# Copying the keys of a pairwise recurrence into PSUM on ScalarE in place of VectorE

## The chip, the cores and the metric

The kernel runs on one core of a Trainium2 chip. A core has five engines with a queue of instructions each: TensorE (PE, with its weight loads PEld), VectorE (DVE), ScalarE (ACT), GpSimd (POOL) and SyncE (SP), which here only starts transfers. Every engine takes its queue in order and waits at an instruction until the semaphores that it names have reached their values. The metric is the device time of one execution in microseconds, the median of several runs.

## The reference

A layer norm feeds a recurrent block and a feed-forward block with fp4-rounded operands, and the product of both is added to the input. There are 16 sequences of 256 steps, 128 features, 16 heads of 8. The part that matters here is the recurrence over time:

```python
xn = _layernorm(x)
def step(carry, x):                      # one step of time, for all sequences and heads
    vec, St = carry                      # vec (b, 128), St (b, 16, 8, 8)
    u, r, c, ca, sa, qt, kt, vt, at, bt = x
    vp = einsum('bpi,pij->bpj', vec.reshape(b, 64, 2), W_block)
    rot = rotate(vp, ca, sa)
    vec_new = u * rot + r * c
    pred = einsum('bhij,bhi->bhj', St, kt)
    delta = vt - pred
    S_new = at * St + bt * (kt[..., :, None] * delta[..., None, :])
    read = einsum('bhij,bhi->bhj', S_new, qt)
    return (vec_new, S_new), (vec_new, read)
s = (concat([rmsnorm(reads), rmsnorm(vec_states)]) @ W_out + b_out) * sigmoid(og)
g = silu(fp4_linear(silu(fp4_linear(xn, w_gate)) * fp4_linear(xn, w_up), w_down))
out = x + s * g
```

## The kernel before

Time is cut into eight chunks of 32 steps. Each engine runs a block `before`, then a `body` for each chunk 0 to 7, then a block `after`; the body number is called c, the pair number m. A body of VectorE is 16 calls of `pair_step`, each of which takes two steps of time at once. One pair is a chain of VectorE instructions, each of which waits for the one ahead of it: the product MP of state and keys (L1633), its sum (L1640), the difference DT (L1644), the outer product of DT and the prepared keys into PSUM bank D_B (L1648, which raises the semaphore `outer`), two decays of the state S (L1658), and the sum of S (L1669, which raises `state`). Between them stand the instructions of the recurrence of `vec` (VP at L1577 and its sum at L1584), every eighth step a copy VH (L1591), and in each pair at most a few instructions of other work, which a `fill` function lists by pair: products HID of the feed-forward part (`h_mul`), scales of the fp4 rounding (`x_scale`, `h_scale`), the sums R of the reads (`reads_reduce`), and so on. The order of every queue is written out by hand; there is no planner.

The keys of a chunk are prepared by GpSimd in SBUF as KK, four rows for each of 16 pairs. VectorE reads them from the PSUM bank K_B, which holds 8 pairs (KPAIRS). So the bank is filled twice per chunk: for pairs 0 to 7 ahead of pair 0, and for pairs 8 to 15 after the outer product of pair 7, which is the last reader of the first half. `load_keys` (L1599) does it on VectorE and raises `kb`; pairs 0 and 8 wait for `kb` ahead of their MP.

Around the recurrence the other engines work on neighbouring chunks. In body c, TensorE projects chunk c+2 (PJ banks), computes the feed-forward part of chunk c (GATE_B, UP_B) and the outputs of chunks c-1 and c-2. ScalarE moves these results out of PSUM and applies functions: CAND, ZV, ZQ and ZR are such evacuations for chunk c+2, SG is the silu of the gate of chunk c, V and v_s belong to the norm of chunk c-2, RS and rq to the norm of the reads of chunk c-1, GT is the output gate of chunk c+1, HM the offset of the fp4 rounding of HID. Where two functions of ScalarE are not in one table, an ACT_TABLE_LOAD stands between them. GpSimd, in body c, multiplies the states of chunk c-1 with the queries (PQ, L644; VectorE's R at L1489 waits for it), prepares the keys of chunk c+1, and does the fp4 rounding (L598, L604, L606, L635). In body 7 it starts on the reads of chunk 7 itself once 13 pairs are done (`early_odd`, `early_even`), and VectorE sums these in pair 15.

Bodies 3 to 6 have the same order on ScalarE, except that body 6 has no chunk c+2, so that the evacuations for it fall away there. In body 7, ScalarE's part after the feed-forward of chunk 6 reads (L1364 to L1370):

```python
silu_down(prv)
vec_sqrt(prv2)
reads_square(prv)   # waits for VectorE's R of chunk 6, both halves
h_offset(ch)        # HM, for GpSimd's rounding of chunk 7
vec_scale(prv2)
reads_sqrt(prv)
vec_square(prv)
```

Of the kernel before, what the change touches and what calls it, by code (L numbers as in the profile page):

```python
# [13 lines left out]
NM = CT // 2  # L14
# [20 lines left out]
XN1_DONE, XN1_EVAC = 9, 8  # L35
LAGS = {0: 6, 1: 3}
KEYS_SP = 12


def build(nc, hidden, wcols, bcols, conv_rows, conv_cols, wblk, wffn_gate, wffn_up, wffn_down,  # L40
# [5 lines left out]
    with ExitStack() as ctx:  # L46
# [158 lines left out]
        def has(c, d):  # L205
            return c is None or 0 <= c + d < NC
# [660 lines left out]
        def _(act):  # L867
# [108 lines left out]
            def evac_cand(ch):  # L976
                c = num(ch)
                act.wait_ge(s["pj_done"], done(c, "cand"))
                if past(c):
                    act.wait_ge(s["rc_done"], c)  # L980
                a.activation(CAND[:, :], PJ[0 if c == 0 else 1][:, :], ACT.Silu, bias=b_all[:, 2:3]).then_inc(s["pj_evac"], 1)
# [98 lines left out]
            def evac_rotations(ch):  # L1080
# [4 lines left out]
                for f in range(2):  # L1085
                    act.wait_ge(s["pj_done"], done(c, "rot") + f)
                    a.activation(ZR[:, :, f, :], PJ[1 - f if c == 0 else f][:, :].rearrange("q (b t) -> q b t", t=CT), ACT.Copy).then_inc(s["f_evac"], 1)

            def copy_xqt(ch):
                c = num(ch)  # L1090
                act.wait_ge(s["xq_tr"], c + 1)
                if past(NG * c):
                    act.wait_ge(s["gu"], NG * c)
                a.activation(XQT[:, :], T_B[:, :], ACT.Copy).then_inc(s["xqt"], 1)
# [98 lines left out]
            def body(ch, c):  # L1193
# [114 lines left out]
                elif c < NC - 1:  # L1308
                    if c > 1:
                        silu_gate(ch, 0)  # L1310
                    if has(c, 2):
                        copy_xnt(nxt2)
                    for t in range(NG):
                        copy_ht(prv, t)
                    silu_down(prv)
                    silu_gate(ch, 1)
                    x_offset(nxt)
                    if has(c, 2):
                        evac_qkv(nxt2, 0)
                    silu_gate(ch, 2)  # L1320
                    if has(c, 2):
                        evac_qkv(nxt2, 1)
                        evac_ang(nxt2)
                        angle_round(nxt2)
                    silu_gate(ch, 3)
                    if has(c, 2):
                        evac_qkv(nxt2, 2)
                        evac_cand(nxt2)
                    if has(c, -2):
                        vec_square(prv2)  # L1330
                    reads_square(prv)
                    if has(c, 2):
                        sine(nxt2)
                    if has(c, -2):
                        vec_sqrt(prv2)
                    if has(c, 3):
                        ln_moments(nxt3)
                        ln_root(nxt3)
                    reads_sqrt(prv)
                    if has(c, 2):  # L1340
                        squares(nxt2)
                    queries_odd(nxt)
                    h_offset(ch)
                    if has(c, 2):
                        norms_sqrt(nxt2)
                    if has(c, -2):
                        vec_scale(prv2)
                    if has(c, 3):
                        ln_normal(nxt3)
                    copy_xqt(nxt)  # L1350
                    if has(c, 2):
                        evac_gates(nxt2)
                        evac_ab(nxt2)
                        evac_rotations(nxt2)
                    out_gate(nxt)
                else:
                    silu_gate(ch, 0)
                    vec_square(prv2)
                    silu_gate(ch, 1)
                    silu_gate(ch, 2)  # L1360
                    silu_gate(ch, 3)
                    for t in range(NG):
                        copy_ht(prv, t)
                    silu_down(prv)  # L1364
                    vec_sqrt(prv2)
                    reads_square(prv)
                    h_offset(ch)
                    vec_scale(prv2)
                    reads_sqrt(prv)
                    vec_square(prv)  # L1370
                    for t in range(NG):
                        copy_ht(ch, t)
                    silu_down(ch)
                    vec_sqrt(prv)
# [15 lines left out]
        def _(dve):  # L1390
# [220 lines left out]
            def pair_step(ch, m, fill):  # L1611
# [51 lines left out]
                    vec_step(ch, *places[5])  # L1663
                else:
                    vec(5)
                if m == KPAIRS - 1:
                    load_keys(ch, KPAIRS)
                dve.wait_ge(s["decay"], n + 1)
                v.tensor_tensor(S[:, new].rearrange("q h j i -> q (h j i)"), S[:, new].rearrange("q h j i -> q (h j i)"),  # L1669
# [205 lines left out]
            def body(ch, c):  # L1875
                k, p = ch
                if c == 0:
                    dve.wait_ge(s["prep0"], 13)
                else:
                    dve.wait_ge(s["prepb"], PREP * c + PREP - 1)  # L1880
                if past(16 * (c - 1)):
                    dve.wait_ge(vo_st, 16 * (c - 1))
                if c == 0:
                    dve.wait_ge(s["vr_set"], 2)
                load_keys(ch, 0)
                for m in range(NM):
                    pair_step(ch, m, first_fill if c == 0 else last_fill if c == NC - 1 else middle_fill)

# [440 lines left out]
```

## Time and profile before

| what | value |
| --- | --- |
| median of 3 runs | 497.17 us (496.21 to 497.72) |
| profiled execution | 498.96 us |
| its span, first to last instruction | 496.9 us |
| PE busy | 379.5 us, 76% |
| DVE busy | 450.4 us, 91% |
| ACT busy | 272.2 us, 55% |
| POOL busy | 359.9 us, 72% |
| mean granted TensorE clock | 0.797 |
| chain that ended last, by engine | DVE 38%, PE 28%, POOL 12%, ACT 12%, issue 6% |

Busy time is the sum of an engine's instructions. The chain that ended last is followed back from the last instruction, at each step to what released it. VectorE is busy for nine tenths of the span, yet holds only 38% of the chain: in parts of each body it has its work done early and waits at one place, mostly for GpSimd's PQ. Times in the rows below count from the start of the span. In this execution body 3 of VectorE begins at 204, body 4 at 264, body 5 at 318, body 6 at 370 and body 7 at 424 us.

### The profile page before, as it was taken

To read this page: it belongs to the slowest core of one execution; us is meant where nothing else is said; L and a number is where in the kernel's file an instruction comes from. 1 tells how busy PE (TensorE), PEld (TensorE's weight loads), DVE (VectorE), ACT (ScalarE), POOL (GpSimd) and SP (SyncE) were. 2 spreads that over 40 slices of the span, in tenths; PEclk is the share of its full clock that TensorE was granted. 3 is DMA by queue.
4 is the path that set the end of the run, shared out by engine and by line. 5 is a ranking of instruction groups with operands and counts; after the bars stand their busy time and mean duration, and the time that the engine had idled before them with its cause. 6 is when DMAs were issued, how large, how long until landed. Compare 5 with 4: busy or idle time off the path is not lost.

```text
span 496.9 us, 6161 instructions
## 1 busy us (share of the span) xinstructions
PE 379.5 (76%) x1343; PEld 224.6 (45%) x1343; DVE 450.4 (91%) x1700; ACT 272.2 (55%) x560; POOL 359.9 (72%) x288
## 2 busy tenths in 40 slices
PE   5879778778779897777878986898876576585626
PEld 2245335344634356453455545453644253164515
DVE  5889999999994997859999999999999999999984
ACT  4475993884798168834774369534643334033322
POOL 3643539929779947997698959996789759833962
PEclk9988999979996897999957997798759555575665
DMA  5233835231942194086405760474228110301233
GB/s 127 33 73 86 169 69 132 61 52 48 192 92 40 52 208 86 21 169 149 75 0 139 148 125 4 116 151 95 32 48 176 43 22 21 85 1 22 65 84 84
DMA packets 158250, 42.20 MB, mean 85 GB/s; under 512 B 141379, under 2 KB 156163, under 8 KB 158214
## 3 DMA queue, kind: packets, MB, share of 16 engines
q1 hardware_dynamic: 156390, 41.36, 39.2%
q10 hardware_dynamic: 1824, 0.46, 0.5%
q8 instruction: 11, 0.18, 0.2%
q14 instruction: 25, 0.20, 0.1%
HBM read 22.40 MB, written 19.14 MB: 84 GB/s over the span
## 4 chain that ended last, share of the span: by engine, by line
DVE 38%; PE 28%; POOL 12%; ACT 12%; issue 6%; DMA 3%; ACTq 1%; SPq 0%; POOLq 0%; DVEq 0%
PE PJ L1947 7%; DVE R L1489 6%; POOL PQ L644 5%; DVE S L1658 4%; DVE MP L1633 4%; DVE D_B L1640 4%; DVE D_B L1648 4%; DVE VP L1577 3%; PE PJ L1959 3%; DVE D_B L1584 3%; PE GATE_B L1985 2%; PE PJ L1950 2%; DVE S L1669 2%; POOL ZR L722 2%; PE UP_B L2029 2%
## 5 line engine op out<-in xcount | busy, mean ns | idle before, releaser
L1947 PE MATMUL PJ<-XC,w_tap 128*128 128x512 f32 x184 | 91.9, 645 | 5.3 <-ACT XC L952 3.3
L644 POOL TENSOR_TENSOR PQ<-S,Q 128x2048 f32<-128x2048 f32 (+4 forms) x25 | 73.7, 2976 | 4.1 <-DVE S L1669 4.1
L1947 PEld LDWEIGHTS PJ<-XC,w_tap 128*128 128x128 f32 x184 | 37.6, 209 | 50.2 <-issue 45.4
L1658 DVE SCALAR_TENSOR_TENSOR S<-S,GA,D_B 128x64 f32<-128x64 f32 x256 | 59.5, 274 | 0.3
L1577 DVE TENSOR_TENSOR VP<-LB,D_B 128x48 f32<-128x48 f32 x256 | 58.1, 227 | 0.4 <-DMA LB<-z_scratch 0.4
L1633 DVE TENSOR_TENSOR MP<-S,K_B 128x256 f32<-128x256 f32 x128 | 53.6, 419 | 3.7
L1648 DVE TENSOR_TENSOR D_B<-K_B,DT 128x256 f32<-128x256 f32 x128 | 54.1, 423 | 1.2
L1640 DVE TENSOR_REDUCE D_B<-MP 128x32 f32<-128x256 f32 x128 | 53.5, 418 | 0.3
L1584 DVE TENSOR_REDUCE D_B<-VP 128x16 f32<-128x48 f32 x256 | 51.7, 202 | 0.1
L2029 PE MATMUL UP_B<-w_gu,XQT 128*128 128x352 f32 x64 | 30.1, 557 | 27.2 <-DVE HID L1448 24.3
L1489 DVE TENSOR_REDUCE R<-PQ 128x256 f32<-128x2048 f32 (+5 forms) x18 | 38.8, 2158 | 8.5 <-POOL PQ L644 7.2
L598 POOL TENSOR_TENSOR HID<-HID,h_s 128x1408 f32<-128x1408 f32 x8 | 20.7, 2589 | 25.2 <-DVE h_s L1427 25.2
L1950 PE MATMUL PJ<-XC,w_all 128*128 128x512 f32 (+1 forms) x64 | 36.0, 663 | 3.6 <-ACT ZV L974 2.4
L1959 PE MATMUL PJ<-YA,w_rot 128*128 128x512 f32 x32 | 23.6, 878 | 18.5 <-ACT RET L1010 18.5
L1669 DVE TENSOR_TENSOR S<-S,D_B 128x128 f32<-128x128 f32 x128 | 36.5, 285 | 0.3
L604 POOL TENSOR_TENSOR HID<-HM,HID 128x1408 f32<-128x1408 f32 x8 | 25.3, 3164 | 15.6 <-ACT HM L933 15.4
L1101 ACT ACTIVATE SG<-GATE_B 128x352 f32<-128x352 f32 x32 | 14.7, 460 | 36.2 <-PE UP_B L2029 36.1
L2024 PE MATMUL GATE_B<-w_gu,XQT 128*128 128x352 f32 x64 | 29.6, 549 | 6.2 <-ACT SG L1101 4.9
L2029 PEld LDWEIGHTS UP_B<-w_gu,XQT 128*128 128x128 f32 x64 | 12.9, 221 | 41.2 <-DVE HID L1448 32.9
L2059 PE MATMUL O_B<-w_dn,HQT 128*128 128x128 f32 (+1 forms) x192 | 30.2, 301 | 0.0
L2047 PE MATMUL T_B<-ident,HID 128*128 128x128 f32 (+1 forms) x96 | 19.8, 322 | 13.0 <-ACT HQT L1109 9.2
L2009 PE MATMUL T_B<-RS,ident 128*128 128x64 f32 x112 | 19.0, 342 | 12.0 <-ACT RS L1123 7.5
(263 smaller groups left out, 991.5 us busy)
## 6 DMA issues: line engine op xcount, KB each, us to landing
z_scratch<-ZR SPq DMA_DIRECT2D x8, 768.0 KB, 4.6
LB<-z_scratch SPq DMA_DIRECT2D x8, 768.0 KB, 6.2
OC<-reads_scratch SPq DMA_DIRECT2D x16, 256.0 KB, 3.3
qk_scratch<-ZQ SPq DMA_DIRECT2D x7, 512.0 KB, 4.3
LB<-qk_scratch SPq DMA_DIRECT2D x7, 512.0 KB, 4.4
v_scratch<-ZV SPq DMA_DIRECT2D x8, 256.0 KB, 3.3
LB<-v_scratch SPq DMA_DIRECT2D x8, 256.0 KB, 3.4
reads_scratch<-VH SPq DMA_DIRECT2D x8, 256.0 KB, 3.1
```

Source lines behind the costliest of these rows:

```text
L644: g.tensor_tensor(PQ[x][:, m0:m1, :, 0:HD].rearrange("q m (h j) i -> q (m h) j i", j=HD), S[:, slot:slot + n].rearrange("q m h j i -> q (m ...
L1489: ins = v.tensor_reduce(R[:, x, m0:m1, :].rearrange("q m l -> q (m l)"), PQ[x][:, m0:m1, :, :].rearrange("q m l i -> q (m l) i"), AX.X, ADD)
L1577: v.tensor_tensor(VP[:, :, :].rearrange("q (g e) f -> q g e f", e=2), LB[p][:, :, 3:6, t].rearrange("q (g e) f -> q g e f", e=2), bcast(VR ...
L1584: v.tensor_reduce(VR[:, slot, :, 0:2], VP[:, :, :].rearrange("q (g e) f -> q g e f", e=2), AX.X, ADD)\
L1633: v.tensor_tensor(MP[:, :, :, :, :], bcast(S[:, slot], 1, 2), bcast(keys[:, 0:2, :].rearrange("q x (h i) -> q x h i", i=HD), 3, HD), MUL). ...
L1640: v.tensor_reduce(PD.rearrange("q l x -> q x l"), MP[:, :, :, :, :].rearrange("q x h j i -> q x (h j) i"), AX.X, ADD).then_inc(s["pred"], 1)
L1648: v.tensor_tensor(OP.rearrange("q x (h j i) -> q x h j i", j=HD, i=HD), bcast(keys[:, 2:4, :].rearrange("q x (h i) -> q x h i", i=HD), 3, HD),
L1658: ins = v.scalar_tensor_tensor(S[:, new, hl].rearrange("q j i -> q (j i)"), S[:, slot, hl].rearrange("q j i -> q (j i)"), GA[p][:, hl, m:m ...
L1669: v.tensor_tensor(S[:, new].rearrange("q h j i -> q (h j i)"), S[:, new].rearrange("q h j i -> q (h j i)"), OP[:, 1], ADD).then_inc(s["sta ...
L1947: ins = mm(o, w_tap[:, (TAP_OF if c else TAP_OF0)[u], j, :], XC[:, :, j:j + CT], start=(j == 0), stop=(j == TAPS - 1))
L1950: ins = mm(PJ[u % 2][0:w, :].rearrange("q (b t) -> q b t", t=CT), w_all[:, col:col + w], XC[:, :, BACK:], start=True, stop=True)
L2029: mm(UP_B[:, 0:F], XQT[:, t * 128:(t + 1) * 128], w_gu[:, 1, :], start=True, stop=True)\
```

## The change

ScalarE gets a function `load_keys` of its own, which does the same copy with `ACT.Copy` when `outer` has reached the last reader of the bank (and, for the first half, when GpSimd has prepared the keys). VectorE keeps the copies of bodies 0 to 2 and the first one of body 3 (`KEYS_ACT = 3`); nine copies move: the second one of body 3 and both of bodies 4 to 7. In ScalarE's queue the copy for a chunk's first half stands at the end of the body ahead of it, in front of `out_gate`. The copy for the second half stands behind `evac_cand` in bodies 3 to 5, behind `vec_sqrt` in body 6, and behind `h_offset` in body 7, where `h_offset` and `load_keys` also go ahead of `reads_square`.

```diff
+KEYS_ACT = 3
 ...
+            def load_keys(ch, m):
+
+                c, p = num(ch), ch[1]
+                if m == 0:
+                    act.wait_ge(s["prepb"], PREP * c + PREP - 1)
+                act.wait_ge(s["outer"], NM * c + m)
+                a.activation(KB, KK[p][:, m:m + KPAIRS, :, :], ACT.Copy).then_inc(s["kb"], 1)
 ...
                     if has(c, 2):
                         evac_qkv(nxt2, 2)
                         evac_cand(nxt2)
+                        load_keys(ch, KPAIRS)
 ...
                     if has(c, -2):
                         vec_sqrt(prv2)
+                    if not has(c, 2):
+                        load_keys(ch, KPAIRS)
 ...
                         evac_rotations(nxt2)
+                    load_keys(nxt, 0)
                     out_gate(nxt)
 ...
                     silu_down(prv)
                     vec_sqrt(prv2)
+                    h_offset(ch)
+                    load_keys(ch, KPAIRS)
                     reads_square(prv)
-                    h_offset(ch)
 ...
-                if m == KPAIRS - 1:
+                if m == KPAIRS - 1 and c < KEYS_ACT:
                     load_keys(ch, KPAIRS)
 ...
-                load_keys(ch, 0)
+                if c <= KEYS_ACT:
+                    load_keys(ch, 0)
```

ScalarE's queue at the border of bodies 6 and 7, before (XQT is the copy of the rounded input of chunk 7, GT its output gate, SG its first gate):

```order
L1155 ACTIVATE V<-O_B,v_s 128x128 x3
L1094 ACTIVATE XQT<-T_B 128x512 [waits gu,xq_tr]
L1024 ACT_TABLE_LOAD [waits gg]
L1024 ACTIVATE GT<-O_B 128x512 [waits og]
L1101 ACT_TABLE_LOAD [waits hmul]
L1101 ACTIVATE SG<-GATE_B 128x352 [waits gu]
L1143 ACTIVATE V<-OC 128x512 [waits sm,vec_outs_loaded]
```

And now:

```order
L1164 ACTIVATE V<-O_B,v_s 128x128 x3
L1103 ACTIVATE XQT<-T_B 128x512 [waits gu,xq_tr]
L1096 ACTIVATE K_B<-KK 128x512 [waits outer,prepb]
L1025 ACT_TABLE_LOAD [waits gg]
L1025 ACTIVATE GT<-O_B 128x512 [waits og]
L1110 ACT_TABLE_LOAD [waits hmul]
L1110 ACTIVATE SG<-GATE_B 128x352 [waits gu]
```

The copy stands ahead of both table loads and of GT and SG, so these now come after VectorE's last outer product of chunk 6.

ScalarE's queue in the middle of body 7, before (GL is the silu of chunk 6's feed-forward output, HM the offset for chunk 7):

```order
L1116 ACTIVATE GL<-O_B 128x512 [waits gg,dn]
L1148 ACT_TABLE_LOAD
L1148 ACTIVATE v_s<-T_B,eps 128x4 [waits fin_v]
L1123 ACTIVATE RS<-R 128x512 [waits rms_sum,rd_red]
L931 ACTIVATE HM<-HID 128x1408 [waits qhp]
L933 ACTIVATE HM<-HM,eps 128x1408 [waits hoff]
L1155 ACTIVATE V<-O_B,v_s 128x128 [waits vinv]
```

And now:

```order
L1125 ACTIVATE GL<-O_B 128x512 [waits gg,dn]
L1157 ACT_TABLE_LOAD
L1157 ACTIVATE v_s<-T_B,eps 128x4 [waits fin_v]
L932 ACTIVATE HM<-HID 128x1408 [waits qhp]
L934 ACTIVATE HM<-HM,eps 128x1408 [waits hoff]
L1096 ACTIVATE K_B<-KK 128x512 [waits outer]
L1132 ACTIVATE RS<-R 128x512 [waits rms_sum,rd_red]
```

HM no longer stands behind RS, which waits for VectorE's sums; the copy stands between the two.

## Rows read from the trace of the kernel before

**Rows 1.** Groups by line, VectorE: copies; times, busy us, mean ns, idle us before.

```profile
L1599 DVE COPY K_B<-KK 128x512 f32<-128x512 f32 x16 | 11.0, 685 | 0.0
```

**Rows 2.** Chain that ended last, body 4: start us, us, what.

```profile
293.44 0.59 DVE K_B L1599
```

**Rows 3.** Timeline, ScalarE then VectorE, body 3: start, us, instruction, [idle before <-releaser].

```profile
239.60 0.69 ACT L981 ACTIVATE CAND<-PJ,b_all 128x512 f32<-128x512 f32 x1 [0.17 <-PE PJ L1950]
240.19 0.62 ACT L1143 ACTIVATE V<-OC 128x512 f32<-128x512 f32 x1
...
243.50 0.26 ACT L1148 ACTIVATE v_s<-T_B,eps 128x4 f32<-128x4 f32 x1 [0.36 <-PE T_B L2120]
...
240.34 0.41 DVE L1633 TENSOR_TENSOR MP<-S,K_B 128x256 f32<-128x256 f32 x1
```

**Rows 4.** Timeline, ScalarE then VectorE, start of body 4.

```profile
263.77 0.60 ACT L1087 ACTIVATE ZR<-PJ 128x512 f32<-128x512 f32 x1 [1.05 <-PE PJ L1959]
...
264.33 0.42 DVE L1633 TENSOR_TENSOR MP<-S,K_B 128x256 f32<-128x256 f32 x1
...
273.96 2.29 DVE L1489 TENSOR_REDUCE R<-PQ 128x256 f32<-128x2048 f32 x1 [1.11 <-POOL PQ L644]
```

**Rows 5.** Timeline, ScalarE then VectorE, middle of body 4.

```profile
291.90 0.69 ACT L981 ACTIVATE CAND<-PJ,b_all 128x512 f32<-128x512 f32 x1 [0.17 <-PE PJ L1950]
...
292.38 0.43 DVE L1648 TENSOR_TENSOR D_B<-K_B,DT 128x256 f32<-128x256 f32 x1
...
294.34 0.41 DVE L1633 TENSOR_TENSOR MP<-S,K_B 128x256 f32<-128x256 f32 x1
```

**Rows 6.** Timeline, VectorE then GpSimd, start of body 5.

```profile
316.15 0.43 DVE L1648 TENSOR_TENSOR D_B<-K_B,DT 128x256 f32<-128x256 f32 x1
...
318.32 0.42 DVE L1633 TENSOR_TENSOR MP<-S,K_B 128x256 f32<-128x256 f32 x1
...
326.23 2.23 DVE L1489 TENSOR_REDUCE R<-PQ 128x256 f32<-128x2048 f32 x1
...
320.99 4.53 POOL L644 TENSOR_TENSOR PQ<-S,Q 128x2048 f32<-128x2048 f32 x1
```

**Rows 7.** Timeline, ScalarE then VectorE, middle of body 6.

```profile
398.88 0.26 ACT L1148 ACTIVATE v_s<-T_B,eps 128x4 f32<-128x4 f32 x1 [1.84 <-PE T_B L2120]
...
400.28 0.41 DVE L1633 TENSOR_TENSOR MP<-S,K_B 128x256 f32<-128x256 f32 x1
```

**Rows 8.** Timeline of ScalarE, VectorE and TensorE around bodies 3/4 and 6/7; then chain.

```profile
257.34 1.28 ACT L1009 ACT_TABLE_LOAD   x1
258.63 0.69 ACT L1009 ACTIVATE UPD<-PJ,b_all 128x512 f32<-128x512 f32 x1
...
421.35 0.46 ACT L1101 ACTIVATE SG<-GATE_B 128x352 f32<-128x352 f32 x1 [3.74 <-PE UP_B L2029]
...
422.08 0.43 DVE L1648 TENSOR_TENSOR D_B<-K_B,DT 128x256 f32<-128x256 f32 x1
...
421.96 1.51 PE L2024 MATMUL GATE_B<-w_gu,XQT 128*128 128x352 f32 x2 [0.65 <-ACT SG L1101]
...
428.32 1.55 PE UP_B L2029 x2
...
432.02 1.19 PE UP_B L2029 x2
```

**Rows 9.** Timeline, ScalarE, GpSimd, then VectorE, second half of body 7.

```profile
452.49 1.36 ACT L931 ACTIVATE HM<-HID 128x1408 f32<-128x1408 f32 x1
...
455.43 3.16 POOL L604 TENSOR_TENSOR HID<-HM,HID 128x1408 f32<-128x1408 f32 x1 [8.91 <-ACT HM L933]
...
468.21 3.72 POOL L644 TENSOR_TENSOR PQ<-S,Q 128x1664 f32<-128x1664 f32 x1
...
466.71 0.29 DVE L1669 TENSOR_TENSOR S<-S,D_B 128x128 f32<-128x128 f32 x1
...
476.18 2.10 DVE L1489 TENSOR_REDUCE R<-PQ 128x208 f32<-128x1872 f32 x1 [1.31 <-POOL PQ L651]
```

## The prediction

> **What bounds the kernel now.** I read the page's busy times first, then the chain that ended last, then the timeline of each engine around the nine copies that move. VectorE is the busiest engine, and one copy costs it 685 ns without idle time ahead of it [rows 1]. Nine of them are 6.2 us, which would be the gain if VectorE set the end everywhere. The chain says that it does not. Of the nine copies four lie on it, in the middle of body 4, at the start of body 5, in the middle of body 6 and at the start of body 7; the first is shown [rows 2]. In the others VectorE is ahead and gives the time back at the sum R in pair 2 of the next body, where it waits for GpSimd's PQ: 1.11 us in body 4 [rows 4]. So from the middle of body 3 to R of body 4, and likewise in body 5 to R of body 6, the path runs over TensorE, ScalarE and GpSimd. In body 7 the path leaves VectorE at HM, which in ScalarE's queue stands behind RS; GpSimd has been idle for 8.91 us when HM comes, and works without a pause to its PQ at 468.21, for which R at 476.18 waits 1.31 us [rows 9].
>
> **The price of a copy on ScalarE.** No row shows ScalarE writing PSUM. The nearest is V, also 128x512, read from SBUF: 0.62 us, and as it starts 0.59 after the 0.69 of CAND, neighbours overlap by 0.10 [rows 3]. From below stands a 128x352 instruction at 0.46 [rows 8], from above a 128x1408 one at 1.36 [rows 9]. I take 0.62. A hand-off between engines lies between nothing and the 0.15 from the end of SG (421.81) to GATE_B (421.96) [rows 8]; I take 0.05. So the keys are there 0.72 after the outer product ends, if ScalarE is free.
>
> **Body 3, second half (1 copy): +0.16.** ScalarE is late here: it waits for TensorE's projections and is through with CAND only when V would start, at 240.19. The copy takes that place, ends at 240.81, and VectorE's product of pair 8, which now starts at 240.34, starts at 240.86 [rows 3]. VectorE loses 0.5 instead of gaining. Everything behind on ScalarE comes 0.52 later, but v_s waited 0.36 for TensorE, so 0.16 is left, and that is on the path [rows 3].
>
> **Body 4, first half: nothing.** The copy follows ZR, shifted to 263.93, starts at about 264.43 and ends at 265.05. The product starts at 265.1 where it started at 264.33, so VectorE is 0.8 late, but at R it has 1.11 to spare [rows 4]. R moves by the 0.16 alone. If that cover were gone, the 0.8 would count in full.
>
> **Body 4, second half: -0.59.** ScalarE is done with CAND at 292.59, before the outer product ends at 292.81, so it waits. The keys are there at 293.53; without the copy, which takes 0.59 of the chain [rows 2], the product would start at 294.34 less 0.59, which is 293.75 [rows 5]. No wait, 0.22 in hand.
>
> **Body 5, first half: -0.25 of 0.68.** The outer product ends at 316.58, the keys come at 317.30, and the product, at 318.32 now, could start at 317.64 [rows 6]. VectorE would reach R 0.16 - 0.59 - 0.68 = 1.11 earlier. But PQ ends at 325.52 and R starts at 326.23 [rows 6], so if GpSimd does not get earlier, only 0.68 is to be had up to here. Sum so far -0.68.
>
> **Body 5, second half, and body 6, first half: +0.16.** The same order on ScalarE as in bodies 3 and 4, and again GpSimd's PQ ends the wait at R. I take the same sum. So far -0.52.
>
> **Body 6, second half: -0.57.** The copy stands behind v_s, which ends at 399.14. It starts at 399.04, ends at 399.66, keys at 399.71; the product at 400.28 could start at 399.69 [rows 7]. So far -1.09.
>
> **Body 7, first half: -0.20.** Here the new wait has something behind it. The copy holds up the load of a table, GT, a second load and SG until the last outer product of body 6, which ends at 422.51 [rows 8]. Before, they were done while ScalarE waited for TensorE. From that end: hand-off 0.05, copy 0.62, load 1.28, GT 0.62, load 1.28, SG 0.46, hand-off 0.15, GATE_B 1.51 make 5.97, so UP_B can start at 428.48. Now it starts at 428.32, released by HID of pair 1 [rows 8], which gets 0.68 earlier and decides no more. UP_B takes 1.55 after idling but 1.19 right behind a GATE_B [rows 8], so it ends at 429.67 instead of 429.87. Everything up to the fourth gate hangs on that end. The copy's 0.68 shrinks to 0.20. So far -1.29. The cover was ScalarE's idle time; it is used up here, and any further delay counts one for one.
>
> The Trainium skill (ScalarE: Activation LUTs, section What ACT_TABLE_LOAD costs) speaks against this place: it gives about 1.28 us for the load and about 1.38 us of drain, 2.66 us for each switch to another set. The duration agrees with the row; the drain does not show, as UPD starts at 258.63 behind a load that ends at 258.62 [rows 8]. By the page the two switches would cost some 2.76 us more, an estimate, and the whole sum would come to about -0.3.
>
> **Body 7, second half: -0.59, and -1.16 from the changed order.** The copy waits on ScalarE for pair 7 and pays like the one of body 4. HM now starts when GpSimd's product is there, which was at 446.52 at the latest (455.43 less the idle 8.91), rather than at 452.49 [rows 9]. So GpSimd can start its rounding more than 5 us earlier, and is no longer what PQ waits for. What is late next is the state after pair 12: S ends at 467.00, less the 0.59 of the copy 466.41, so PQ starts at 466.46 instead of 468.21 [rows 9]. That is 1.75, of which 0.59 is the copy's. R in pair 15 waited 1.31 for that run [rows 9], and is itself 0.59 earlier, so it follows by 1.75. RS moves behind the copy, some 0.8 later relative to VectorE; its users stand four pairs on, so I cost that at nothing.
>
> **Sum.** +0.16 - 0.59 - 0.25 + 0.16 - 0.57 - 0.20 - 0.59 - 1.16 = -3.04 us. The profiled execution would go from 498.96 to 495.9 (span 496.9 to 493.9). It ran 1.8 over the median of the runs, so I put the forecast on that: 497.17 - 3.04 = 494.1.
>
> **Rivals.**
> A. The changed order in body 7 does not pay, because GpSimd meets another wait between its rounding and PQ, which no row here rules out. For it: the 8.91 of idle time shows only that HM came last. Against: PQ's other condition, the state, is within reach. Then 1.16 is missing: -1.88, 495.3.
> B. The table switches cost more behind the copy than a row shows, a second 1.28 each: UP_B 2.56 later in body 7, -0.48, 496.7. Against it stands UPD right behind its load; for it, that the new order is the first in which two switches stand on the path in a row. The rule cited above comes out near this.
> C. Slower: ScalarE writes PSUM at more than twice my price. With x more per copy, x is lost in full at bodies 3 and 5 (on ScalarE's path), in body 6 and at the start of body 7; in the middle of bodies 4 and 7 the loss is x - 0.22, at the start of body 5 x - 0.34, with GpSimd's limit gone since VectorE is then late. That is 7x - 0.78 on top of -3.47 (the sum without the limit at R). It breaks even at x = 0.61, a copy of 1.23; at 1.5 (x = 0.88) the time is 1.9 up, 499.1. For it: no row of such a write. Against: columns, not the target, set the length of every instruction here, 0.46, 0.62 and 1.36 for 352, 512 and 1408.
> D. ScalarE's wait doesn't release in time, or a delay passes on in bodies 4 to 6, so that only body 7's second half is left: -1.75, and a small loss at body 7's start of 0.5, in all -1.2, 495.9.
>
> **How the numbers follow.** Forecast 0.62, own range 493.0 to 495.2: below, GpSimd moves along in body 5 and VectorE's whole 0.68 counts there, and the runs scatter by 0.75; above, a copy of 0.72 and the same scatter. A 0.14, B 0.08, D 0.10, C 0.06. The range 492.5 to 496.4 leaves out C, half of B and the tails. This kernel's measurement tells 0.3%, 1.5 us, from no change: faster is below 495.7, slower above 498.7. The forecast is faster but for a few in a hundred, A in two cases of three, D in four of ten; B and the rest are the same; C is slower, with a few more for what I do not see. That makes 0.76, 0.18 and 0.06.
>
> **What would show it.** In the profile after: K_B<-KK on ScalarE near 0.62, seven copies on VectorE; pair 8's product waiting half a us in bodies 3 and 5, none in bodies 4 and 7; R still released by PQ in bodies 4 and 6, and now in body 5 too; at the start of body 7 two loads in one piece behind the copy and UP_B released by GATE_B; HM some 5 us ahead of RS, and PQ of the last body released by S, not by GpSimd's own queue. The forecast is wrong if a copy costs over 0.8 us, if pair 8 waits in bodies 4, 6 or 7, or if the last PQ starts as late as now against the state.

## The result and the profile after

The kernel after took 494.51 us in the median (488.17 to 496.44, 20 runs), beside 497.62 for the kernel before on the same chip (494.53 to 500.38, 20 runs). The ratio is 0.989, 95% interval 0.9856 to 0.9923; on the 497.17 us of the prediction that is 491.7 us, faster as forecast, but below the forecast of 494.1 and just below the range's 492.5. The medians lie 3.11 us apart, a ratio of 0.994, which is the forecast's (3.04 us); the 0.989 is that of the means, without the six runs of after that lie more than 1.5% over its fastest one. That matters since the times of after form two groups. With all later runs of it, 8 of 32 lie between 488.17 and 490.64 (median 489.25) and 24 from 493.14 up (median 495.28); none lies between. The first, faster ones are called the lower group here, the others the upper one. Of 89 runs of before, median 497.72, one is below 494.5. So the forecast is nearly right for three runs in four and 5 us off for the fourth. That the median comes out as forecast is in part luck: it depends on which group has more runs. Why a second group appears is the question of the experiments.

The profiled run of after is one of the lower group: 489.07 us, span 487.3. The copies are where the change put them, shown by the groups by line, ScalarE then VectorE (busy us, mean ns, then idle us ahead and its releaser), which answer to [rows 1]:

```profile
L1096 ACT ACTIVATE K_B<-KK 128x512 f32<-128x512 f32 x9 | 5.4, 600 | 17.5 <-DVE D_B L1662 17.5
...
L1613 DVE COPY K_B<-KK 128x512 f32<-128x512 f32 x7 | 4.8, 685 | 0.0
```

A copy costs ScalarE 0.60 us, forecast 0.62. The middle of body 3, ScalarE then VectorE, against [rows 3]:

```profile
236.80 0.69 ACT L982 ACTIVATE CAND<-PJ,b_all 128x512 f32<-128x512 f32 x1 [0.17 <-PE PJ L1965]
237.38 0.59 ACT L1096 ACTIVATE K_B<-KK 128x512 f32<-128x512 f32 x1
...
238.08 0.42 DVE L1647 TENSOR_TENSOR MP<-S,K_B 128x256 f32<-128x256 f32 x1
```

The copy starts as CAND ends and pair 8's product follows it by 0.11 us: here ScalarE was barely late. The start of body 4, against [rows 4]:

```profile
258.35 0.60 ACT L1088 ACTIVATE ZR<-PJ 128x512 f32<-128x512 f32 x1 [1.05 <-PE PJ L1974]
260.42 0.60 ACT L1096 ACTIVATE K_B<-KK 128x512 f32<-128x512 f32 x1 [1.48 <-DVE D_B L1662]
...
261.36 0.42 DVE L1647 TENSOR_TENSOR MP<-S,K_B 128x256 f32<-128x256 f32 x1
...
269.57 2.29 DVE L1503 TENSOR_REDUCE R<-PQ 128x256 f32<-128x2048 f32 x1 [0.22 <-POOL PQ L645]
```

ScalarE is through with ZR 1.48 us before the outer product releases it, VectorE does not wait for its keys, and R waits 0.22 for PQ where it waited 1.11. The start of body 7 (ScalarE, then TensorE), against [rows 8]:

```profile
414.81 0.60 ACT L1096 ACTIVATE K_B<-KK 128x512 f32<-128x512 f32 x1 [10.30 <-DVE D_B L1662]
415.43 1.28 ACT L1025 ACT_TABLE_LOAD   x1
416.73 0.60 ACT L1025 ACTIVATE GT<-O_B 128x512 f32<-128x512 f32 x1
417.34 1.28 ACT L1110 ACT_TABLE_LOAD   x1
418.64 0.46 ACT L1110 ACTIVATE SG<-GATE_B 128x352 f32<-128x352 f32 x1
...
420.55 1.38 PE L2044 MATMUL UP_B<-w_gu,XQT 128*128 128x352 f32 x2
```

Copy, two loads, GT and SG follow without a gap; UP_B starts 5.74 us behind the copy's start (forecast 5.92). The second half of body 7 (ScalarE, GpSimd, VectorE), against [rows 9]:

```profile
438.74 1.37 ACT L932 ACTIVATE HM<-HID 128x1408 f32<-128x1408 f32 x1
...
444.36 0.60 ACT L1096 ACTIVATE K_B<-KK 128x512 f32<-128x512 f32 x1 [2.76 <-DVE D_B L1662]
444.90 0.61 ACT L1132 ACTIVATE RS<-R 128x512 f32<-128x512 f32 x1
...
441.68 3.16 POOL L605 TENSOR_TENSOR HID<-HM,HID 128x1408 f32<-128x1408 f32 x1 [3.10 <-ACT HM L934]
...
458.57 7.38 POOL L645 TENSOR_TENSOR PQ<-S,Q 128x1664 f32<-128x1664 f32 x2 [0.47 <-DVE S L1683]
...
466.53 2.10 DVE L1503 TENSOR_REDUCE R<-PQ 128x208 f32<-128x1872 f32 x1 [0.17 <-POOL PQ L652]
```

HM starts 6 us ahead of RS, PQ is released by the state S and not by GpSimd's own queue, and R's wait is 0.17 instead of 1.31.

### The profile page after: what moved, and what is told of

Read it like the earlier page. It is cut to its first block, busy times and chain, and to the rows that moved or that the text cites. A ratio compares the mean times of both kernels' runs of the same rounds, so it can differ in the third digit from the quotient of the medians.

```text
span 487.3 us, 6165 instructions
## 1 busy us (share of the span) xinstructions
PE 378.0 (78%) x1343; PEld 226.2 (46%) x1343; DVE 446.0 (92%) x1691; ACT 277.9 (57%) x569; POOL 360.1 (74%) x288
## 4 chain that ended last, share of the span: by engine, by line
DVE 37%; POOL 21%; PE 17%; ACT 13%; issue 8%; DMA 3%; ACTq 1%; SPq 0%; POOLq 0%; DVEq 0%
DVE R L1503 6%; POOL PQ L645 6%; DVE S L1672 4%; DVE MP L1647 4%; DVE D_B L1662 4%; PE PJ L1962 4%; DVE D_B L1654 4%; DVE VP L1591 3%; DVE D_B L1598 3%; POOL ZR L723 2%; DVE S L1683 2%; POOL HID L605 2%; POOL HID L607 2%; PE UP_B L2044 2%; DVE HID L1462 2%
## 5 line engine op out<-in xcount | busy, mean ns | idle before, releaser
L1962 PE MATMUL PJ<-XC,w_tap 128*128 128x512 f32 x184 | 87.7, 620 | 5.4 <-ACT XC L953 3.3
L1962 PEld LDWEIGHTS PJ<-XC,w_tap 128*128 128x128 f32 x184 | 35.7, 198 | 47.5 <-issue 42.7
L2044 PE MATMUL UP_B<-w_gu,XQT 128*128 128x352 f32 x64 | 31.7, 583 | 17.6 <-DVE HID L1462 14.6
L2039 PE MATMUL GATE_B<-w_gu,XQT 128*128 128x352 f32 x64 | 31.2, 576 | 11.8 <-ACT SG L1110 10.4
L1974 PE MATMUL PJ<-YA,w_rot 128*128 128x512 f32 x32 | 21.0, 793 | 16.7 <-ACT RET L1011 16.7
L2074 PEld LDWEIGHTS O_B<-w_dn,HQT 128*128 128x128 f32 (+1 forms) x192 | 28.2, 221 | 1.2 <-ACT HQT L1118 1.1
L2044 PEld LDWEIGHTS UP_B<-w_gu,XQT 128*128 128x128 f32 x64 | 14.1, 235 | 31.0 <-DVE HID L1462 21.4
```

The costliest lines, as they stand in the source:

```text
L1962: ins = mm(o, w_tap[:, (TAP_OF if c else TAP_OF0)[u], j, :], XC[:, :, j:j + CT], start=(j == 0), stop=(j == TAPS - 1))
L2044: mm(UP_B[:, 0:F], XQT[:, t * 128:(t + 1) * 128], w_gu[:, 1, :], start=True, stop=True)\
L2074: ins = mm(O_B[:, u * 128:(u + 1) * 128], HQT[u % 2][0:w, n, :], w_dn[0:w, n, :], start=(n == 0), stop=(n == 2))
```

## The two groups

A later profile of the same kernel (494.86 us, span 493.1) fell in the upper group. Its start of body 4, the same four places:

```profile
263.14 0.60 ACT L1088 ACTIVATE ZR<-PJ 128x512 f32<-128x512 f32 x1 [0.86 <-PE PJ L1974]
263.63 0.60 ACT L1096 ACTIVATE K_B<-KK 128x512 f32<-128x512 f32 x1
...
264.36 0.42 DVE L1647 TENSOR_TENSOR MP<-S,K_B 128x256 f32<-128x256 f32 x1 [0.88 <-ACT K_B L1096]
...
273.33 2.29 DVE L1503 TENSOR_REDUCE R<-PQ 128x256 f32<-128x2048 f32 x1 [1.00 <-POOL PQ L645]
```

Here ScalarE is late: the copy stands behind ZR, VectorE waits 0.88 for its keys, and R still waits 1.00 behind that. ZR waits for TensorE's rotation. TensorE in the tail of body 3, first in the run of the lower group, then in that of the upper:

```profile
245.42 3.79 PE L2000 MATMUL GATE_B<-SQ,ident 128*128 128x128 f32 x16 [1.30 <-ACT SQ L1034]
249.14 1.32 PE L2113 MATMUL UP_B<-bout_row,ones_row 1*128 1x512 f32 x2
250.38 1.16 PE L2116 MATMUL UP_B<-w_os,OC 128*128 128x128 f32 x8
251.38 0.60 PE L1988 MATMUL T_B<-ident,XH 128*128 128x128 f32 x4
255.44 2.87 PE L1974 MATMUL PJ<-YA,w_rot 128*128 128x512 f32 x4 [3.46 <-ACT RET L1011]
```

```profile
247.61 3.78 PE L2000 MATMUL GATE_B<-SQ,ident 128*128 128x128 f32 x16 [1.84 <-ACT SQ L1034]
251.32 2.07 PE L2113 MATMUL UP_B<-bout_row,ones_row 1*128 1x512 f32 x2
253.32 2.08 PE L2116 MATMUL UP_B<-w_os,OC 128*128 128x128 f32 x8
255.19 1.06 PE L1988 MATMUL T_B<-ident,XH 128*128 128x128 f32 x4
259.51 3.59 PE L1974 MATMUL PJ<-YA,w_rot 128*128 128x512 f32 x4 [3.26 <-ACT RET L1011]
```

From the start of the sums of squares (L2000) to the rotation (L1974) it is 10.02 us in the one and 11.90 in the other: output projection and transposes of XH take nearly twice as long, at the lower of TensorE's two levels. The granted clock (the number behind POOL's busy time) in stretches of 5 us, lower group, then upper:

```profile
240.00:245.00 5.00, 3.50 (x24) 3.26 (x24) 4.86 (x19) 4.92 (x21) 3.00 (x2) 0.77 0.35 56
245.00:250.00 5.00, 4.58 (x18) 3.98 (x18) 4.90 (x26) 4.31 (x8) 4.67 (x5) 0.54 0.00 0
250.00:255.00 5.00, 1.98 (x14) 1.35 (x12) 4.93 (x24) 4.97 (x12) 4.92 (x2) 1.00 0.00 0
```

```profile
240.00:245.00 5.00, 3.80 (x30) 3.42 (x30) 4.93 (x17) 4.78 (x16) 1.97 (x2) 1.00 0.51 81
245.00:250.00 5.00, 3.16 (x18) 3.00 (x18) 4.90 (x25) 4.94 (x13) 4.84 (x4) 0.57 0.02 3
250.00:255.00 5.00, 5.00 (x17) 3.27 (x17) 4.93 (x23) 3.83 (x11) 4.67 (x4) 0.50 0.00 0
```

In the first the clock fell to 1.2 GHz earlier (0.77 in the first stretch) and was back at 2.4 when the output projection came; in the other it fell later and stayed down. The work is the same in both. The Trainium skill (TensorE: Matmul & The Clock Gate, Part 1: The HAM clock gate) says that the chip's watch on activity is free-running and does not start with the kernel, so that one kernel can meet the change of clock at other instructions from run to run. That fits these two traces; no run here shows it by itself.

The two runs part before the first moved copy, which stands in the middle of body 3. In the tail of body 2 the clock was 1.00 between 200 and 205 us in the run of the lower group and 0.50 in that of the upper, and VectorE, in pair 15 of body 2, waits for the output projection in the upper one alone:

```profile
200.59 0.69 DVE L1559 TENSOR_TENSOR SM<-UP_B,V 128x512 f32<-128x512 f32 x1
```

```profile
204.19 0.69 DVE L1559 TENSOR_TENSOR SM<-UP_B,V 128x512 f32<-128x512 f32 x1 [2.37 <-PE UP_B L2116]
```

## The experiments

Theory 1: TensorE's clock decides between the groups, through the chain from its second projections and tails over ScalarE and GpSimd to R. Theory 2: VectorE alone sets the time, so a copy is worth the same in every run. Ratios are to the runs of before of the same job, with their 95% intervals; a tail is the stretch of 10.0 or 11.9 us above. The medians of before lie between 497.53 and 498.23 in the four jobs, so a time of one job beside a group of another is good to some 0.7 us.

**The kernel after again.**

> The changed kernel once more. Theory 1 (clock): the changed queues give about -3 us, as forecast, while TensorE's second group of projections in body 3 runs at the lower of its two clock levels, since ScalarE is then late with the copy behind CAND, and about -8 us when that group runs at the higher level, since the copy is then on time and VectorE's gain is not handed back at R. So the times fall into two groups, 488 to 491 and 493 to 496, with little between them, and a profile of the upper group shows 8 projections taking over 5 us ahead of CAND in body 3 and pair 8 waiting about 0.5 us. Theory 2 (VectorE alone): nine copies of about 0.65 us less, near -6 us in every execution, and the spread is chance: one group around 491, and profiles of low and high times differ nowhere in particular.

Median 494.67 (489.57 to 500.14, 11 runs), ratio 0.9918 (0.9884 to 0.9952): two runs at 489.57 and 490.29, the others from 493.25 up. The profile is the 489.57 run; both tails take 10.0. So there are two groups, as theory 1 has it, and not one. Its place for the cause, the second projections ahead of CAND, does not hold: here, in the lower group, pair 8 of body 3 starts 0.16 us later behind the outer product of pair 7 than in any profile of the upper group below that has its copy on ScalarE. What goes with the groups is the tails.

**The changed order alone**, on the kernel before:

```diff
                     vec_sqrt(prv2)
+                    h_offset(ch)
                     reads_square(prv)
-                    h_offset(ch)
```

> The kernel before with only the order in body 7 changed: the offset HM of the rounding ahead of the square RS; all copies stay on VectorE. Forecast's step: GpSimd rounds 5 us earlier, its last early PQ is then released by the state S: -1.2 us. Rival A of the forecast: GpSimd meets another wait before PQ: 0.0 us.

497.16, ratio 0.9983 (0.996 to 1.0006). Too small for the times to tell, but not for the trace: R in pair 15 starts without a wait, and VectorE's gain against before grows by 1.14 us between pairs 11 and 15 of body 7. The forecast was 1.16, so rival A falls.

```profile
473.94 2.10 DVE L1489 TENSOR_REDUCE R<-PQ 128x208 f32<-128x1872 f32 x1
```

**The nine copies alone**, the kernel after without the changed order:

```diff
-                    h_offset(ch)
-                    load_keys(ch, KPAIRS)
                     reads_square(prv)
+                    load_keys(ch, KPAIRS)
+                    h_offset(ch)
```

> The changed kernel with body 7's old order (RS, then the copy, then HM). If the changed order is worth 1.2 us, this is 1.2 to 1.6 us slower than the changed kernel in the same group of times; if rival A holds, it is equal to it.

496.97, ratio 0.9964 (0.9934 to 0.9994), three of 12 runs at 491.8 to 493.7. The profile (496.76) has both tails at 11.9. Pair 0 waits 1.96 us for its copy in body 4, with R still waiting 1.00 behind it, and R in pair 15 waits 2.33, 1.02 more than in [rows 9]: without the new order, 1.1 us of what the copies gained is given back there. Against the upper profile of after VectorE loses 2.23 us between pairs 3 and 15 of body 7, and the median of the nine slower runs, 497.29, lies 2.0 over after's upper one: with the copies in place the order is worth more than the 1.2 to 1.6 expected.

```profile
474.18 2.10 DVE L1503 TENSOR_REDUCE R<-PQ 128x208 f32<-128x1872 f32 x1 [2.33 <-POOL PQ L652]
```

**GT ahead of the copy at the border of bodies 6 and 7:**

```diff
+                    if not has(c, 2):
+                        out_gate(nxt)
                     load_keys(nxt, 0)
-                    out_gate(nxt)
+                    if has(c, 2):
+                        out_gate(nxt)
```

> The changed kernel with, in body 6 alone, GT ahead of the copy for chunk 7, so that one table load and GT (1.9 us) no longer wait for VectorE's last outer product of body 6. If the hold on ScalarE limits the start of body 7 as forecast, UP_B of the second gate starts with HID of pair 1 and ends 0.5 us earlier: 0.5 us faster than the changed kernel in the same group. If the hold costs nothing: no change.

489.86 (487.78 to 495.6, 6 runs), ratio 0.9848 (0.9804 to 0.9892). ScalarE, then TensorE:

```profile
415.85 0.60 ACT L1096 ACTIVATE K_B<-KK 128x512 f32<-128x512 f32 x1 [6.30 <-DVE D_B L1665]
416.46 1.28 ACT L1110 ACT_TABLE_LOAD   x1
417.76 0.46 ACT L1110 ACTIVATE SG<-GATE_B 128x352 f32<-128x352 f32 x1
...
420.90 1.54 PE L2047 MATMUL UP_B<-w_gu,XQT 128*128 128x352 f32 x2 [1.02 <-DVE HID L1465]
```

One load is left behind the copy, UP_B is released by HID again, and VectorE keeps the 0.54 us that it gave back in pairs 1 to 3 of body 7. So that price was the hold on ScalarE. Four of six runs in the lower group is too few to say that the edit makes it commoner.

**XH's transposes ahead of the output projection**, on TensorE, bodies 3 to 6:

```diff
+                    transpose_xq(nxt)
                     if has(c, -2):
                         final_reads(prv2)
-                    transpose_xq(nxt)
```

> TensorE transposes the normalised block (XH, L1988) ahead of the output projection (L2113, L2116) instead of behind it, in bodies 3 to 6; all else as in the kernel after. Theory 1 (the kernel after has two speeds, and what sets them is whether TensorE is granted 2.4 or 1.2 GHz in the tails of bodies 3 and 4, because the chain there runs over XH's transposes, XQT, RET and the rotation to GpSimd's PQ and VectorE's R): where the clock is at 1.2 GHz, XQT on ScalarE no longer waits 1.79 us for the transposes, the rotation starts up to 1.8 us earlier, and ScalarE's ZR, for which GpSimd waited 1.46 us, no longer holds it up; about 1.5 us less in body 4 and again in body 5, so runs of the upper group (493 to 496) come to 490.5 to 493, runs of the lower group (488 to 491) stay; ratio to before 0.984 to 0.989. Theory 2 (the groups arise elsewhere; in these bodies VectorE alone sets the time): the same two groups in the same place, ratio 0.989 to 0.993.

491.63 (489.04 to 492.05, 6 runs), ratio 0.9879 (0.9843 to 0.9915). No run in the upper group, of which after has 24 in 32. Four of the six, 491.39 to 492.05, lie between after's two groups, where theory 1 had put the upper one. TensorE in the tail of body 3:

```profile
246.72 3.78 PE L2000 MATMUL GATE_B<-SQ,ident 128*128 128x128 f32 x16 [1.26 <-ACT SQ L1034]
250.30 0.82 PE L1988 MATMUL T_B<-ident,XH 128*128 128x128 f32 x4
251.05 1.12 PE L2113 MATMUL UP_B<-bout_row,ones_row 1*128 1x512 f32 x2
...
256.73 3.78 PE L1974 MATMUL PJ<-YA,w_rot 128*128 128x512 f32 x4 [3.47 <-ACT RET L1011]
```

The projection now fills TensorE's wait for RET, and the tail takes 10.01 although the rotation itself runs at the lower level (3.78). The edit leaves the tail of body 2 as it was; that the four runs owe their 2 us and more over the lower median to that tail fits, but none of them was profiled.

**The output projection twice**, with the same result, in the tails of bodies 3 and 4:

```diff
+                if c in (1, 2):
+                    for t in range(NG):
+                        mm(sums_bank(c)[:, t * 128:(t + 1) * 128], OC[...], w_os[:, 0, :], start=False, stop=(t == NG - 1))
+                    mm(sums_bank(c)[:, :], ones_row[:, :], bout_row[:, :], start=True, stop=False)
```

> TensorE does the output projection (bias row and four products, L2113 and L2116) twice in the tails of bodies 3 and 4, with the same result; all else as in the kernel after. It takes there 2.5 us more at 2.4 GHz and 4.1 us more at 1.2 GHz, which is what the low clock does to this stretch and more. Theory 1: the rotation and ScalarE's ZR come that much later; GpSimd had 1.1 us in hand at ZR in the lower group, so about 1.4 us more at R in each of the bodies 4 and 5, no run below 490.5, and up to 3 us more in each of the two bodies in the upper group (499 to 502). Theory 2 (VectorE alone): at most 0.5 us more in either group, runs at 488 to 490 still there.

497.95 (496.27 to 505.19, 10 runs), ratio 1.0001 (0.9973 to 1.003, from the lower six runs alone): two groups, 496.27 to 498.62 and 504.50 to 505.19, with medians 7.9 and 9.6 us above those of after's groups. Theory 2 allowed 0.5. It is more than theory 1 allowed too: in the profile (505.19) both tails take 15.91, pair 0 of body 4 waits 4.55 for its copy, and the tail of body 5, which the edit does not touch, takes 11.91 where it took 9.74 in the upper profile of after. The 1.1 us that I put in GpSimd's hand at ZR is there in the lower group only; why that group rose by 7.9 and not by some 2.8 stays open, as no run of it was profiled here.

```profile
268.66 0.42 DVE L1647 TENSOR_TENSOR MP<-S,K_B 128x256 f32<-128x256 f32 x1 [4.55 <-ACT K_B L1096]
```

**The copies in the middle of bodies 3 and 5 back on VectorE:**

```diff
-                        load_keys(ch, KPAIRS)
+                        if c == 4:
+                            load_keys(ch, KPAIRS)
...
-                if m == KPAIRS - 1 and c < KEYS_ACT:
+                if m == KPAIRS - 1 and (c <= KEYS_ACT or c == 5):
```

> The copies in the middle of bodies 3 and 5 go back to VectorE; the other seven stay on ScalarE. Theory 1, with the prediction's view of these two bodies (the path runs over TensorE and ScalarE there, the two copies cost 0.16 each and gain nothing): 0.3 us less in the upper group, about 1.2 us more in the lower group, where VectorE sets the time; lower-group runs 490 to 491.5. Theory 2 (each copy on VectorE costs its 0.6 us everywhere): 1.2 us more in every run, upper group 495 to 497.

492.93 (490.72 to 494.59, 5 runs), ratio 0.9907 (0.987 to 0.9943). The two runs below 492, 490.72 and 491.17, lie 1.5 to 1.9 over the lower median of after, where 1.2 was expected; the other three, 492.93 to 494.59, lie under its upper median of 495.28, not over it as theory 2 has it. The profile is one of these (494.59, tails 11.9), beside 494.86 of after with such tails: VectorE saves nothing in the middle of body 3 (0.0 instead of 0.6), but R of body 4 starts at 273.14, in after at 273.33, both behind 1.00 of waiting. So in the upper group these copies are worth nothing, nearly as the prediction had it (a loss of 0.16 each), and in the lower group 0.7 to 1.0 each, by two runs.

**The last gate products behind the fourth projection** (bodies 3 to 5, TensorE):

```diff
-                    gate_up(ch, 3)
                     if has(c, 2):
                         project(nxt2, *TURNS[3])
+                    gate_up(ch, 3)
+                    if has(c, 2):
```

> In bodies 3 to 5 TensorE's fourth projection (taps of the values) goes ahead of the last gate and up products, so that TensorE works where it waited for VectorE's HID. Theory 1: TensorE's second projection group ends up to 1.9 us earlier whenever that wait was there, ScalarE reaches CAND, the copy and v_s that much earlier, pair 8 of bodies 3 and 5 no longer waits for its copy (0.17 to 0.5 us each); upper-group runs gain 0.5 to 2 us, lower-group runs nothing; ratio 0.985 to 0.990. Against it, the gate products come 1.8 us later, which is hidden as long as pair 12 does not wait for SG. Theory 2 (VectorE alone): nothing changes, 0.989 to 0.993.

493.99 (489.93 to 495.54, 12 runs), ratio 0.9912 (0.9881 to 0.9942): no gain clear of the noise, three runs below 491 and nine above 492, so the expectation failed. Its profile (490.37, tails 10.0) is of the lower group, where nothing was expected; but in the upper profile of after CAND was in time too (0.77 us ahead of pair 7's S in body 3, and pair 8 does not wait), so there was nothing to win. The wait for HID is not what divides the groups.

**GT first and the transposes first together:**

> Both edits that paid alone, on the kernel after: TensorE transposes XH ahead of the output projection in bodies 3 to 6, and in body 6 ScalarE's out_gate (table load and GT) goes ahead of the copy of the first half of body 7's keys. Theory 1 (clock in the tails of bodies 3 and 4): the upper group falls by about 3 us from the first edit and by another 0.5 from the second, runs between 488 and 491.6, none above 492, ratio 0.979 to 0.985. Theory 2 (VectorE alone; the groups arise elsewhere): the second edit's 0.5 us only, two groups, ratio about 0.985 to 0.988 with runs at 493 and above.

490.84 (488.55 to 493.82, 6 runs), ratio 0.9853 (0.9816 to 0.989). Five runs at 488.55 to 491.92, and one at 493.82 that should not have been there by theory 1; its profile was not taken. The version beats before clearly; it and the version with GT first alone cannot be told apart.

**The transposes first on the kernel before:**

> The kernel before, with XH's transposes ahead of the output projection in bodies 3 to 6 and nothing else changed: all nine copies stay on VectorE. Theory 1: GpSimd's PQ, for which VectorE waited 1.11 us at R in body 4 and a like time in body 6, comes 1.2 to 1.5 us earlier where the clock is at 1.2 GHz, so up to 1.1 us each in bodies 4 and 6 (and what body 5 gives): 495 to 496.5, ratio 0.994 to 0.998; and what then remains between it and the kernel with both edits is what the copies and the changed order give once TensorE's clock no longer matters, 5 us and more. Theory 2: no change, ratio 0.998 to 1.002.

495.68 (493.11 to 496.35, 12 runs), ratio 0.994 (0.9918 to 0.9962). Both tails take 10.01, and R in body 4 does not wait any more (1.11 in [rows 4]):

```profile
271.62 2.23 DVE L1489 TENSOR_REDUCE R<-PQ 128x256 f32<-128x2048 f32 x1
```

Nor does R wait in body 5, and in body 6 only 0.15; VectorE is the bound there. So this edit is worth 2.5 us to the kernel before (medians), and 2.5 to 2.8 to the kernel after: with the edit that one saved 5.9 against before in its job, without it 3.1 and 3.4. No run of it comes below 493. The kernel with both edits and the moved copies is another 4.8 us faster in the same job, 5 and more having been expected.

**Two more profiles.**

> The kernel before once more, for a second profile. Theory 1: the stretch from the start of the sums of squares to the rotation in the tails of bodies 3 and 4 takes 11.9 us where the clock is at 1.2 GHz through the output projection, and 10 us where it has risen by then; with the first, R in body 4 waits about 1.1 us for PQ, with the second it does not wait and the time is 1 to 2 us lower. Theory 2: the wait at R is the same in both.

502.5 us, tails 11.91 and 11.91, R in body 4 waits 0.58 (in [rows 4] 1.11, with a tail of 11.90 too). Behind the second of these tails R does not wait at all: in body 5 VectorE waits 1.39 earlier, at HID for ScalarE's SG. CAND ends 1.36 us ahead of pair 7's S in body 3. No tail of 10.0 was caught in bodies 3 and 4, so half of this expectation stays untested.

> The kernel after once more, for a profile. Theory 1: if the time is in the upper group (493 to 496), the clock is at 1.2 GHz from before the sums of squares to the rotation in the tails of bodies 3 and 4, this stretch takes 11.9 us as in the profile of before, the first pair of body 4 waits about 2 us for its copy, and R behind it still waits for PQ, so that what is saved against a profile of before in the same state is the forecast's 3.0 us within 0.7; if the time is in the lower group, the stretch takes 10 us in both tails. Theory 2: the stretch does not tell the groups apart.

This is the upper profile shown above: tails 11.90 and 11.91. The wait for the copy is 0.88, not 2; the rest is as theory 1 had it.

Of the kernels with the moved copies, seven profiles have the tails' order of after. They all go together: both tails at 10.0 in the four at 489.07, 489.57, 489.61 (GT first) and 490.37 (fourth projection), both at 11.9 in the three at 494.59, 494.86 and 496.76 (without the new order of HM). The tail of body 2, which no edit touches, goes with them: in the four VectorE does not wait for the output projection in pair 15 of body 2, in the three it waits 2.36, 2.37 and 1.89, and from the first S of body 2 to that of body 3 it is 60.5 to 60.8 us in the four and 63.2 to 64.2 in the three. One does not force the other: the profile of before has no such wait, and a tail of 11.9 in body 3.

## Why the prediction was right and where it failed

VectorE's gain from step to step, from the starts of S in two profiles, minus is earlier. The third column is after in the upper group against the profile of before; the last sets it against the second profile of before, which has its tails at 11.9 too (a run of 502.5 us, 3.85 more than after already at pair 3 of body 3):

| step | forecast | after, lower group | after, upper group | upper, same tails |
| --- | --- | --- | --- | --- |
| up to pair 3 of body 3, no change yet | 0 | -1.84 | +0.44 | not counted |
| body 3, to pair 15 | +0.16 | -0.41 | -0.57 | -0.60 |
| body 4, to pair 3 | 0 | -2.13 | -0.50 | +0.57 |
| body 4, to pair 15 | -0.59 | -0.58 | -0.58 | -0.60 |
| body 5, to pair 3 | -0.25 | -0.52 | +1.83 | +0.36 |
| body 5, rest, and body 6, to pair 3 | +0.16 | -1.78 | -2.06 | -0.81 |
| body 6, to pair 15 | -0.57 | -0.53 | -0.55 | -0.54 |
| body 7, to pair 3 | -0.20 | -0.15 | -0.14 | -0.13 |
| body 7, to pair 15 | -1.75 | -1.72 | -1.72 | -1.73 |
| sum | -3.04 | -9.66 | -3.85 | -3.48 |

**Right:** the price of a copy; the middles of bodies 4 and 6, where [rows 5] and [rows 7] showed time in hand; the start of body 7 with its two loads on the path, where the cover was used up as worked out; and the last line, 0.58 for the copy and 1.14 for the order. Rivals A to C did not happen, and of D only a part, in the upper group: the first pairs of bodies 4 and 5 wait 0.88 and 1.05 for their copies there. No copy came near 1.23 us. The table switches cost what the rows gave: GT starts 0.02 behind the end of its load and SG 0.02 behind the second, so the second 1.28 of rival B did not come. The Trainium skill (ScalarE: Activation LUTs, What ACT_TABLE_LOAD costs) states a drain of some 1.38 us for each switch besides; none shows on this path.

**Failed:** the terms "+0.16", "nothing" and "-0.25" of bodies 3 to 6, with the sentence under them that "the path runs over TensorE, ScalarE and GpSimd" and that VectorE gives its gain back at R. The mechanism exists; its place is not fixed. I took the lateness of that chain in one profile for a property of the kernel. It depends on TensorE's clock in that execution. In the profile of before, CAND ended 0.34 us after S of pair 7 in bodies 3 and 5, from which both +0.16 came; in the second profile of before, and in the two with one order changed, it ended 1.36 ahead (the granted clock in the 10 us ahead of CAND in body 3 was 0.83 in the first and 1.00 in these three), and in none of the nine profiles with these copies on ScalarE was pair 8 more than 0.16 late, where half a us was forecast. And in the profile of the prediction the tails of bodies 3 to 5 happened to be 11.9, 10.0 and 11.9, and PQ bound R in bodies 4 and 6 but not in 5. R in body 5, which was to wait for PQ now, waits 0.02 at most in the three profiles of after. With both tails at 10.0 the chain hardly holds VectorE up (in the lower profile R waits 0.22, 0 and 0.49 in bodies 4 to 6), and each copy counts nearly in full: at the start of body 4 the 0.72 of the copy, 0.89 of the wait at R and the 0.44 that HID waited for SG make 2.05 of the 2.13. The range failed with it: "GpSimd moves along" was allowed for in body 5 alone, where it can happen in bodies 4 to 6 at once.

In the upper group the sum is nearly right (-3.48 against -3.04 in the last column), but not by its terms: the starts of bodies 4 and 5 lose 0.57 and 0.36, where nothing and a gain of 0.25 were forecast, and the middle of body 3 and the stretch up to pair 3 of body 6 gain 0.60 and 0.81, where a loss of 0.16 each was forecast. That these cancel is luck.

Of the 5.8 us between the two profiles of after, 2.3 are there by pair 3 of body 3, ahead of any moved copy, 1.6 and 2.3 arise at the starts of bodies 4 and 5, behind the two tails, and 0.4 goes back in between. The 2.3 arise in body 2 and at the start of body 3, around the tail of body 2, and are not the moved copies' doing: up to there the instructions are those of the kernel before. Counted from the first S of body 2, the three upper profiles of the seven are 1.4 to 2.3 behind the lower one of after by pair 3 of body 3, and the other lower ones at most 0.3. So the groups go with three tails, and the first of them lies ahead of every moved copy.

**Open:** what sets the clock in a tail, and why the runs of before show no such groups, though VectorE's wait in the tail of body 2 comes and goes there too (none in the first profile, 2.35 us in the second). The profiles of after show which level it had, and two edits show that what the level costs depends on what stands between sums and rotation; no run set the clock itself, and no edit touched the tail of body 2. The runs also don't say whether a run of before with both tails at 10.0 is as fast as the one with the transposes first.

## What to carry to other kernels

Before a gain is capped at a wait for another engine, ask whether that engine's lateness is the same in each execution. Where TensorE's clock changes level inside the chain behind the wait, work the sum out for both levels and let the range hold both. Set two profiles of one kernel beside each other from the start of the span: what differs ahead of the first changed instruction is not the change's. And where one order leaves a queue's long product in front of a short one that the critical chain needs, while a wait follows behind, swap them: here no run of after with that swap alone came near the upper group's median.

## What was not expected of the hardware

The same instructions in the same order took 10.0 or 11.9 us by the level that TensorE's clock was granted, 1.00 or 0.50 in one stretch, though TensorE had the same instructions ahead of them. Two groups of runs of the kernel after, whose profiles differ in three such stretches, lie 6.0 us apart in the median. The transposes first, which make two of the three take 10.0 at either level, gave 2.5 to 2.8 us in the median to the kernel after, and 2.5 to the kernel before. ScalarE copied 128x512 from SBUF to PSUM in 0.60 us, where VectorE needs 0.685, and about as fast as it moves the same size within SBUF (0.62, [rows 3]).
